# Sixteen tiles of tokens sorted by expert in place of nine experts over all tokens

## What was changed

The shared expert still runs over every image, in the layer's timetable (`sa`, `sb`, `sd`), and its result is added to the residual, which is written to the output as the base. The routed experts run on sorted tokens. For each image the rank of a token within its two experts is counted (`rk`, a matmul with a triangle of ones), which gives each token two row numbers in a DRAM buffer `slots`, where each expert has a region of rows. Six indirect DMAs of GpSimd per image (`scat`) write the normalised tokens there with their eight weights and their number; each waits until the one before has landed. Rows that no token fills hold zeros and a spare number (`fill`, 41 copies of 256 rows between DRAM buffers, early in the kernel). Then 16 tiles of 256 rows follow: tile t, t below 8, has the first 256 rows of expert t, and the other 8 go to experts with more rows than that, by a table made in the kernel (`tot`), or to spare rows. A tile is loaded, transposed on TensorE, split, put through its expert, weighted by ScalarE (`weigh`), and added to the output in DRAM by two indirect DMAs of GpSimd that accumulate, each of which waits for the one before. For the last 8 tiles the weights are loaded a second time, into the buffers of experts that are done (`refill`): ScalarE makes the high parts, GpSimd the low parts.

```diff
+SLOTS = 256
+REGION = 5 * SLOTS
+SPARE = NE * REGION
+N_ROWS = SPARE + SLOTS + 16
+RW = D + NE + 1
+N_OUT = B * TP + SLOTS
+MORE = 8
+TILES = NE + MORE
...
-            yield at + AT[name], step
+                           ("wo1", ("st", 3, b)), ("ln3", ("ln", 3, b)), ("xt3", ("xt", 3, b)),
+                           ("gl", ("gl", b)), ("gate", ("gate", b)), ("cwT", ("cwT", b)), ("rk", ("rk", b)),
+                           *((("scat"), ("scat", b, n)) for n in range(2 * NC))):
+            yield at + AT[name] + (AT["SCAT_STEP"] * step[2] if name == "scat" else 0), step
+        at = AT["SH"] + b * AT["SH_STEP"]
+        yield at, ("sa", b)
+        yield at + 0.1, ("sb", b)
+        yield at + AT["SH_STEP"] + 0.2, ("sd", b)
+    yield AT["tot"], ("tot",)
+    yield AT["tr"], ("tr0",)
+    for n in range(N_FILL):
+        yield AT["FILL"] + n * AT["FILL_STEP"], ("fill", n)
     for p in range(2, 6):
         yield AT[f"W{p}"], ("split", p)
-    for e in range(4):
+    for e in range(6):
         yield AT[f"E{e}"], ("split", 6 + e)
...
@@ -164,21 +193,27 @@
 
     for _, step in sorted(timetable(), key=lambda entry: entry[0]):
         yield step
-    for b in range(B):
-        for e in range(NE + 1):
-            yield ("expert", b, e)
-            if b == 0 and e + 4 <= NE:
-                yield ("split", 10 + e)
-
-
-
-V_STEPS = {"tok", "xt", "lat", "p1", "mT", "pv", "wo", "fk", "kv", "v1", "kvm", "z", "o", "wo1", "gate", "cwT"}
-A_STEPS = {"q", "k", "v", "p2", "xf", "r", "q1", "k1", "qe", "ke", "kT", "xx", "gl"}
+
+
+def tail():
+
+    for t in range(TILES):
+        yield ("tile", t)
+        if t < 3:
+            yield ("split", 12 + t)
+        elif t - 3 < MORE:
+            yield ("refill", t - 3)
...
@@ -447,21 +515,30 @@
                     return n, Wfh[:, a - mid0:a - mid0 + n], Wfl[:, a - mid0:a - mid0 + n], n
...
-                src = experts[p - len(PIECES)]
+                i = p - N_PIECES
+                if i == 0:
+                    sp.wait_ge(tab_ok, 1)
+                e = sp.value_load(tab[0:1, 0, i:i + 1], min_val=1, max_val=NE)
+                src = experts[bass.ds(e, 1)].rearrange("o p n -> (o p) n")
             sp.dma_start(stage[:, p % 2, 0:n], src).then_inc(s_stage[p % 2], 16)
 
...
+        def load_slots(t):
+            if t >= 2:
+                sp.wait_ge(meta_ok, t - 1)
+                if t > 2:
+                    sp.wait_ge(tr_full, t - 2)
+            if t < NE:
+                src = slots[REGION * t:REGION * t + SLOTS]
+            else:
+                at = sp.value_load(tab[0:1, 1, t - NE:t - NE + 1], min_val=0, max_val=SPARE)
+                src = slots[bass.ds(at, SLOTS)]
+            sp.dma_start(xs[:, t % 2].rearrange("p h w -> p (h w)"),
+                         src.rearrange("(p h) w -> p (h w)", h=2)).then_inc(s_xs[t % 2], 16)
+
...
             elif kind == "mT":
                 move_max(step[1])
-            elif kind == "split" and loaded < n_pieces:
+            elif kind == "fill":
+                n = step[1]
+                sp.dma_start(slots[SLOTS * n:SLOTS * n + SLOTS], spare).then_inc(s_rows, 16)
+            elif kind == "split":
+                load_piece(loaded)
+                loaded += 1
+            elif kind == "sd":
+                b = step[1]
+                sp.wait_ge(v_free, FREE_NO[step] + 1)
+                sp.dma_start(out[TP * b:TP * b + TP].rearrange("(t p) d -> p t d", p=TC), X[:, b]).then_inc(s_base[b], 16)
+            elif kind == "tr0":
+                sp.wait_ge(s_scat, 16 * B * 2 * NC)
+                sp.wait_ge(s_base[0], 16)
+                sp.wait_ge(s_base[1], 16)
+                for t in range(2):
+                    load_slots(t)
+        for step in tail():
+            kind = step[0]
+            if kind == "tile" and step[1] + 2 < TILES:
+                load_slots(step[1] + 2)
+            elif kind in ("split", "refill") and loaded < N_PIECES + MORE:
                 load_piece(loaded)
                 loaded += 1
         for b in range(B):
-            sp.wait_ge(acc_free, b + 1)
-            sp.dma_start(out[b].rearrange("(c p) t -> p c t", p=128), outb[:, b % 2]).then_inc(s_out[b % 2], 16)
-        for n in range(2):
-            sp.wait_ge(s_out[n], 16 * (B // 2))
+            sp.wait_ge(s_base[b], 16)
+        sp.wait_ge(s_add, 16 * 2 * TILES)
...
+        def up(u, at, wh, wl, xh, xl, n):
+
+            for m in range(2):
+                for c in range(2):
+                    a = 2 * D * c + at + 128 * m
+                    ins = exact(u[:, m, 0:n], wh[:, a:a + 128], wl[:, a:a + 128], xh[:, c], xl[:, c], c == 0, c == 1)
+            return ins
+
+        def slot_major(u, t):
+
+            for c in range(2):
+                for h in range(2):
+                    ins = pe.transpose(u[:, c, 128 * h:128 * h + 128], xs[:, t % 2, h, 128 * c:128 * c + 128], cc("ident"))
+            return ins
+
         pe.wait_ge(s_wt, 16)
...
-            elif kind == "expert":
...
+            elif kind == "rk":
+                b = step[1]
+                pe.wait_ge(mk_ok, b + 1)
+                u = unit(step)
+                ones = cc("ones")[0:TC, 0:TL]
+                pe.matmul(u[0:TL, 0, 0:NC * NE], cc("tri")[0:TC, :], mk[:, b].rearrange("p t e -> p (t e)"),
+                          start=True, stop=False)
+                pe.matmul(u[0:TL, 0, NE:NC * NE], ones, mk[:, b, 0:2].rearrange("p t e -> p (t e)"), start=False, stop=False)
+                ins = pe.matmul(u[0:TL, 0, 2 * NE:NC * NE], ones, mk[:, b, 0], start=False, stop=b == 0)
+                if b:
+                    for t in range(NC):
+                        ins = pe.matmul(u[0:TL, 0, NE * t:NE * t + NE], ones, run[:, b], start=False, stop=t == NC - 1)
+                ins.then_inc(v_full, 1)
+            elif kind == "tot":
+                pe.wait_ge(run_ok, B)
+                u = unit(step)
+                pe.matmul(u[0:128, 0, 0:NE], cc("ones")[0:TC, :], run[:, B], start=True, stop=True).then_inc(v_full, 1)
+            elif kind in ("sa", "sb"):
+                b = step[1]
+                if step == ("sa", 0):
+                    pe.wait_ge(w_lo, len(PIECES) + 1)
+                pe.wait_ge(v_free, FREE_NO["xt", 3, b] + 1)
+                u = unit(step)
+                up(u, 0 if kind == "sa" else D, *We[0], XMh[:, b], XMl[:, b], TP).then_inc(
+                    a_full if kind == "sa" else v_full, 1)
+            elif kind == "sd":
+                b = step[1]
+                pe.wait_ge(v_free, FREE_NO["cwT", b] + 1)
+                pe.wait_ge(h_ok, b + 1)
+                u = unit(step)
+                wh, wl = We[0]
+                bias_h, bias_l = w("eb", 0)
+                for t in range(NC):
+                    dst = flat(u)[0:TC, D * t:D * t + D]
+                    pe.matmul(dst, cwx[:, b, tok(t)], bias_h, start=True, stop=False)
+                    pe.matmul(dst, cwx[:, b, tok(t)], bias_l, start=False, stop=False)
+                    for c in range(2):
+                        a = 4 * D + D * c
+                        ins = exact(dst, ehh[:, b % 2, c, tok(t)], ehl[:, b % 2, c, tok(t)], wh[:, a:a + D], wl[:, a:a + D],
+                                    False, c == 1)
+                ins.then_inc(v_full, 1)
+            elif kind == "tr0":
+                pe.wait_ge(s_xs[0], 16)
+                slot_major(unit(step), 0).then_inc(v_full, 1)
+
...
+        def down(t):
+
+            n = B + t
+            wh, wl = We[1 + t % NE]
+            pe.wait_ge(h_ok, n + 1)
+            if t:
+                pe.wait_ge(y_ok, t)
+            else:
+                finished(0, n_big - 1)
+            for h in range(2):
+                for c in range(2):
+                    a = 4 * D + D * c
+                    part = slice(128 * h, 128 * h + 128)
+                    ins = exact(ACC[:, h, 0:D], ehh[:, n % 2, c, part], ehl[:, n % 2, c, part], wh[:, a:a + D], wl[:, a:a + D],
+                                c == 0, c == 1)
...
+        for step in tail():
+            if step[0] != "tile":
+                continue
+            t = step[1]
+            wh, wl = We[1 + t % NE]
+            if t < NE:
+                pe.wait_ge(w_lo, len(PIECES) + t + 2)
+            else:
+                pe.wait_ge(more_lo, t - NE + 1)
+            if t:
+                pe.wait_ge(tr_lo, t)
+                pe.wait_ge(ma_free, t)
+            else:
+                pe.wait_ge(v_free, FREE_NO["tr0",] + 1)
+                finished(0, n_big - 3)
+            up(UP_A, 0, wh, wl, XSh[:, t % 2], XSl[:, t % 2], SLOTS).then_inc(ma_full, 1)
+            if t + 1 < TILES:
+                pe.wait_ge(s_xs[(t + 1) % 2], 16 * ((t + 1) // 2 + 1))
+                if t:
+                    pe.wait_ge(tr_lo, t)
+                else:
+                    for n in range(2):
+                        finished(1, len(RINGS[1]) - 1 - n)
+                slot_major(TR, t + 1).then_inc(tr_full, 1)
+            if t:
```

(234 more changed lines are left out.)

250 lines of the change are left out of this document (115 added, 135 removed).

## The computation

```python
def _L1_ffn_ref(x, gate_w, gate_b, sw1, sb1, sw2, sb2, rw1, rb1, rw2, rb2):
    ...
    hs = jnp.einsum('bsd,ndf->nbsf', x, sw1) + sb1[:, None, None, :]
    shared_out = jnp.einsum('nbsf,nfd->bsd', _swiglu(hs), sw2) + sb2.sum(0)
    probs = jax.nn.softmax(x @ gate_w + gate_b, axis=-1)
    topk_probs, topk_idx = jax.lax.top_k(probs, TOP_K)
    cw = jnp.sum(jax.nn.one_hot(topk_idx, N_EXPERTS, dtype=x.dtype) * topk_probs[..., None], axis=2)
    hr = jnp.einsum('bsd,edf->ebsf', x, rw1) + rb1[:, None, None, :]
    out_e = jnp.einsum('ebsf,efd->ebsd', _swiglu(hr), rw2) + rb2[:, None, None, :]
    routed_out = jnp.einsum('ebsd,bse->bsd', out_e, cw)
    return shared_out + routed_out
...
h = h + _L1_ffn_ref(_layernorm(h, axis=-1), ...)
```

## Baseline

| | |
|---|---|
| time, median of 3 runs | 581.5 us (581.36 to 581.88) |
| profiled execution: its own time | 580.13 us |
| profiled execution: span | 578.3 us |
| TensorE (PE) busy | 465.0 us, 80% |
| VectorE (DVE) busy | 334.8 us, 58% |
| ScalarE (ACT) busy | 231.0 us, 40% |
| GpSimd (POOL) busy | 138.9 us, 24% |
| mean granted TensorE clock, of full speed | 0.838 |

### Profiler output for the unedited kernel

One profiled execution on the slowest core, in us unless ns is written; L12 is line 12 of the kernel. 1 busy time (PEld: TensorE's weight loads), 2 busy tenths in 40 slices (PEclk: granted clock), 3 DMA queues, 4 the chain that ended last, 5 costly groups with the idle time before them and its releaser, 6 DMA issues.

```text
span 578.3 us, 8469 instructions
## 1 busy us (share of the span) xinstructions
PE 465.0 (80%) x3252; PEld 387.8 (67%) x3252; DVE 334.8 (58%) x669; ACT 231.0 (40%) x453; POOL 138.9 (24%) x221
## 2 busy tenths in 40 slices
PE   4376488888988989687499998353899999999996
PEld 3255365465555547365499877342889999999996
DVE  5732756646565573635443645756596566556664
ACT  0322246564364464665467665331441111121111
POOL 9721502122125211312420341311570000000000
PEclk9767579788598568686799988665999999999999
DMA  8336312241231410000100011101130000000000
GB/s 223 95 101 121 91 39 82 50 93 39 58 58 45 97 55 2 1 0 2 34 22 2 1 59 52 52 4 54 56 110 1 19 2 1 18 1 2 20 1 19
DMA packets 11101, 25.78 MB, mean 45 GB/s; under 512 B 1338, under 2 KB 8026, under 8 KB 10282
## 3 DMA queue, kind: packets, MB, share of 16 engines
q1 hardware_dynamic: 11060, 25.23, 16.9%
HBM read 19.73 MB, written 5.28 MB: 43 GB/s over the span
## 4 chain that ended last, share of the span: by engine, by line
PE 43%; DVE 14%; ACT 4%; issue 3%; POOL 0%; DVEq 0%; ACTq 0%
PE unit L536 13%; PE unit L538 12%; PE unit L537 12%; DVE st L1129 2%; DVE ehh L1137 1%; PE unit L739 1%; PE unit L563 1%; ACT xn L870 1%; DVE xm L1254 1%; DVE ehl L1138 1%; DVE X L1242 1%; DVE gq L1349 1%; DVE gt L1351 1%; DVE X L1288 1%; DVE sig L1285 1%
## 5 line engine op out<-in xcount | busy, mean ns | idle before, releaser
L1211 DVE TENSOR_REDUCE mx<-unit 86x2 f32<-86x514 f32 x96 | 63.7, 686 | 34.6 <-PE unit L632 34.0
L1027 ACT ACTIVATE es<-unit,cst 128x258 f32<-128x258 f32 x72 | 30.3, 473 | 121.2 <-PE unit L538 121.1
L536 PE MATMUL unit<-XMh,We 128*128 128x258 f32 x256 | 72.5, 283 | 0.7 <-ACT es L1027 0.7
L537 PE MATMUL unit<-XMl,We 128*128 128x258 f32 x256 | 72.2, 282 | 0.0
L538 PE MATMUL unit<-XMh,We 128*128 128x258 f32 x256 | 72.1, 282 | 0.0
L955 ACT ACTIVATE P<-unit 86x516 f32<-86x516 f32 x96 | 55.0, 588 | 31.1 <-PE unit L649 31.0
L632 PE MATMUL unit<-Kst,Qst 128*86 128x258 f32 x192 | 53.6, 379 | 12.3 <-DVE mx L1211 4.9
L649 PE MATMUL unit<-Qst,Kst 128*86 128x258 f32 x192 | 51.1, 359 | 12.6 <-DVE mx L1211 8.7
L632 PEld LDWEIGHTS unit<-Kst,Qst 128*86 128x86 f32 x192 | 30.0, 200 | 40.3 <-ACT P L955 14.6
L1370 DVE SCALAR_TENSOR_TENSOR eg<-unit,cst,es 128x258 f32<-128x258 f32 x64 | 28.1, 481 | 47.8 <-PE unit L538 47.4
L536 PEld LDWEIGHTS unit<-XMh,We 128*128 128x128 f32 x256 | 48.2, 188 | 0.9 <-issue 0.9
(11 more groups left out here) (237 smaller groups left out, 1174.3 us busy)
## 6 DMA issues: line engine op xcount, KB each, us to landing
stage<-experts SPq DMA_DIRECT2D x9, 768.0 KB, 4.2
qk_scratch<-qh SPq DMA_DIRECT2D x8, 258.0 KB, 2.7
qk_scratch<-ql SPq DMA_DIRECT2D x8, 258.0 KB, 2.7
Qst<-qk_scratch SPq DMA_DIRECT2D x8, 258.0 KB
Kst<-qk_scratch SPq DMA_DIRECT2D x8, 258.0 KB
stage<-weights SPq DMA_DIRECT2D x3, 512.0 KB, 3.6
xps<-patches SPq DMA_DIRECT2D x4, 338.6 KB, 9.8
Qst<-qk_scratch SPq DMA_DIRECT2D x8, 129.0 KB
```

Source lines behind the costliest of these rows:

```text
L536: pe.matmul(dst, lh, rh, start=first, stop=False)
L537: pe.matmul(dst, lh, rl, start=False, stop=False)
L1027: ins = act.activation(es[:, n % 2, m], UP_A[:, m, 0:TP], ACT.Silu, bias=cst[:, a:a + 1])
L1211: dve.tensor_reduce(mx[:, i % 2, n // 4, a:a + 2], u[0:TC, :, 0:T], AX, ALU.max).then_inc(v_free, 1)
```

## On the chip

Slower: a run takes 27.7% more time than it did.

The changed kernel takes 743.57 us (median; 741.47 to 745.09, 4 runs), the kernel before, measured beside it, 581.69 us. The ratio is 1.277, with a 95% interval of 1.273 to 1.282: slower by 162 us. The profiled execution spans 739.3 us.

The account below looks back on a forecast made before the run. The prediction took chained transfers, sorting scatters and then adding scatters, as the bound: tile 0 near 437 us, 6 for the first tile, 102 for 32 adds, span 545, plus 3 gives 548 us (522 to 594).

Parts of the forecast that it names:

- TensorE is rid of about 65 us: TensorE after about 404 us: 1364 matmuls (170 us) give way to 96 us of matmuls and 9 us of transposes.
- Low parts hidden in the flight of the adds: Tail of tiles: eight second low parts, 3.6 us each on GpSimd behind 4.2 us loads, lie in the adds' flight.
- the forecast span of 545 us: End of the whole execution: tile 0 near 437 us, 6 us for the first tile, 102 us of adding scatters.
- An adding scatter takes 3.2 us: Tail of tiles: estimated time per adding scatter, two a tile one after another, 6.4 us; 32 take 102 us.
- The prediction's way to a slower kernel: Tail of tiles: an adding scatter takes 4.7 us, 32 take 150, time about 596 us; slower given 0.21.
- Tile 0 starts near 437 us: Start of the tiles: after the last image's weights, slot numbers, scatters with backlog, load and first transposes.
- the 443 of the sum: Tile 0's first add: the start near 437 us and 6 us for the first tile.
- The backlog of scatters: Ahead of the tiles: six scatters take 19 us, more than the 16 between images; about 9 us adds up.
- The 16 us taken from one image's weights to the next's: Ahead of the scatters: each image's weights ready 16 us after the last, the fourth's at 402.6 us.
- the 3 us from span to time: Whole kernel: time lies 3 us above the span as before, so span 545 gives 548 us.

## Review

### Why the prediction was wrong

The kernel was forecast at 548 us and took 743.6. The main cause is a circle of four queues in the tail of 16 tiles, which the prediction did not see. SyncE issues a tile's load of slots (its rows of sorted tokens) behind the load of a weight piece (one expert's weights); that piece waits for a buffer that GpSimd frees with the low part of an earlier piece; GpSimd's list has that low part behind the two adding scatters of an earlier tile; and TensorE's list has the transposes of the slots ahead of the down projection whose result the next adds carry. So the adds, the low part, the slot load and the projections of ten tiles followed one another in place of overlapping, 21.4 us a tile. With only GpSimd's order changed, the low part ahead of the adds, the kernel took 657.8 us: 86 of the 162 us that the change costs. Broken at two other places, by issuing the pieces from another queue and by making the second low parts on VectorE, it took 666.6 and 670.2 us (one run each).

TensorE's lower clock is a small part: on the chain of waits of one tile (626.8 to 628.9 us, granted 0.50 of full, the 1.2 GHz level) ten matmuls took 0.21 us each where those right behind them (granted 1.00, 2.4 GHz) took 0.12, and four transposes 1.1 us where 0.44 was seen in tile 0 at 1.00; at the faster level the tile would save an estimated 1.6 of its 21 us.

**TensorE is rid of about 65 us: right in the count, and worth nothing.** Matmuls were to fall from 1364 to 768 at 0.125 us, with 9 us of transposes added. From 404 us on the traces show 1346 before and 833 after, transposes included: 513 fewer, 64 us at that price. Its whole busy time fell by less, from 465.0 to 431.4 us, while its mean granted clock was 0.67 of full in the long stretch of waits, where it was 1.00 at the end before. But from 404 us on it no longer set the end.

**Low parts hidden in the flight of the adds: the step that failed.** The prediction said that the eight second low parts (of the weights that are loaded again) "lie in the flight of the adds". They do start in it: the low part begins as soon as the second add is issued. What the prediction priced was the busy time (3.6 us, measured 4.0), where what counted was who waits for the low part: the piece load, and behind it in the same queue the slot load, which needs neither. Nor did it count the three low parts of first loads that also stand behind the adds of a tile; those tiles went at the same 21 us. Between the forecast span of 545 us and the 739.3 measured, this stretch is most of the difference: from tile 0's first add at 482.4 us to tile 9's at 675.5 are nine steps of 21.5 us where 6.4 was forecast, 136 us more. Not all of it is the circle. With the low part ahead of the adds the same nine steps took 105 us, so 88 of the 136 hang on that order. By the 8.3 us that two adds take where they alone set the pace, an estimated 17 are the price of the adds, and some 30 stayed even in the better order; what held those was not taken apart.

**An adding scatter takes 3.2 us: too low.** It took 3.6 to 4.8 us to land, median 3.8, and the next one starts 0.3 us later, so a tile whose pace the adds set takes 8.3 us. The prediction's way to a slower kernel was an add of 4.7 us, ending at 596 us; that bound was real and the smaller of the two. The six steps from tile 9's adds to tile 15's, and the last pair to the end, took 64 us where 45 was forecast (19 us); the first two of the six still had low parts among them and took 9.6 and 10.3 us, the other four 8.2 to 8.6. With both adds of a tile in flight, on top of the low part first, the kernel took 625.9 us, 32 less.

**Tile 0 starts near 437 us: 31 us too early.** Its transposes began at 468.5 us, and its first add at 482.4, 39 us later than the 443 of the sum: between the two, where 6 us was put, 14 passed. The backlog of scatters was forecast, but far too small. The prediction had the last image's six scatters wait about 9 us for those ahead of them; the first of the six was issued 28.6 us after its row numbers were ready. All 24 scatters are one chain. It began at 371.4 us although the first image's numbers were there at 360.1, because GpSimd's list had a normalisation step in front that waited for ScalarE until 367.8, and it landed 94 us later, 3.9 us a scatter where 3.2 was taken. Alone a scatter takes 2.7 us from issue to issue; with low parts and weight loads in between (395 to 424 us) it took 4.5 to 4.9, and from 424 to 447 us, when the four stores of the base are issued (420 to 436 us), 5.4 to 6.5. The last image's row numbers came at 421.4 us, not 407 (its ranks were ready 10 us later than the weights before, and from there to the numbers it took 8.5 us, not 4), but by this trace the chain was already later than that, so it cost nothing here. With half of the scatters left out the kernel with two adds in flight fell from 625.9 to 605.6 us.

**Two readings were rough, with little effect.** The 16 us taken from one image's weights to the next's are a mean over the three gaps before, which were 19.2, 19.7 and 9.0 us. And the 3 us from span to time set a median against the span of one execution, whose own time is 1.8 us above it.

136 us in the first ten tiles, 19 behind them and 39 ahead of them are 194 us, the difference of 739.3 and 545.

**What stays above the kernel before.** With the low part first and both adds of a tile in flight the kernel still takes 625.9 us. Beside the scatters it is the second loading that holds it: left out, it takes that kernel to 603.5 us (one run). The two runs were not joined, so whether both together come under 581.5 us was not measured. Nor was a kernel tried whose scatters don't wait for each other: the order of their writes to the slots would then be open.

### What to carry to other kernels

Where several engines walk lists in a fixed order, price a step by its followers in every list it stands in, not by its busy time: write down for one turn of the loop which instruction waits for which, queues included, and look for a circle that passes through a transfer more than once. A load with a wait in front held back all later loads of its queue (here for 177 of 203 us), so a load that waits for a slow producer should not share a queue with one that the critical engine needs next. Work taken off the bounding engine is worth only what the next chain leaves; here an estimated 64 us of matmuls went for 56 transfers that wait for each other, at 2.7 to 4.1 us and more each.

### What the runs showed of the hardware

- A scatter that adds cost more than one that writes, though the two also differ in size and target: 1.56 against 0.92 us of GpSimd for the issue, and 3.8 against 2.5 us to landing (medians), for 128 rows of 1 KB and 96 rows of 1.06 KB.
- Both stretch beside other traffic: the plain one up to 6.2 us when the base was stored, the adding one up to 6.6 with two in flight and weight loads beside them.
- The Trainium skill, DMA: Bandwidth & Descriptors, section Anatomy of one DMA, gives about 2.0 us and the bytes at 436 GB/s for a transfer of this path, by which a scatter of 96 rows would take an estimated 2.2 us. The plain scatter's 2.4 to 2.5 us alone agrees roughly; by the same fit 128 rows would take an estimated 2.3 us, and the adding scatter's 3.8 does not agree.
- A cast of VectorE from SBUF to SBUF took 3.25 us, and not its 0.43, while GpSimd subtracted on 128 x 1536 elements, and ended 0.3 us after that subtraction. The Trainium skill, SBUF — State Buffer, section Who interferes with whom, states that such a cast can need the ports that VectorE shares with GpSimd, and that the later one waits for the whole instruction of the other; the trace agrees.
